# The experts of a mixture layer on 8 cores: two up products beside the choice, both halves of a product grouped, the last sums in two banks

**Trace summary.** How to read it: one execution, slowest core, us unless ns; L and a number is a source line. 1 busy time by engine, 2 the same in 40 slices (tenths; PEclk the granted TensorE clock), 3 DMA queues, 4 the chain that set the end, 5 groups by cost and what they waited for, 6 DMA issues and landing times.

```text
span 660.0 us, 7590 instructions; the slowest of 8 cores (654.4 to 660.0 us)
## 1 busy us (share of the span) xinstructions
PE 547.1 (83%) x2611; PEld 288.2 (44%) x2611; DVE 534.5 (81%) x566; ACT 490.5 (74%) x873; POOL 379.1 (57%) x188
## 2 busy tenths in 40 slices
PE   8988687768787898878776878799898998888986
PEld 3543343334342344334343434235697643433463
DVE  3788999999999577999999999954542655889745
ACT  5888879788984589887978898532366655999952
POOL 2799989699888167998989988903142000000000
PEclk9978888888889997888888888997799799989999
DMA  8156767966642005474472643100000120000000
GB/s 233 28 142 170 197 158 164 196 143 159 124 109 50 0 16 129 119 172 126 111 183 77 168 117 112 46 0 1 0 1 1 49 113 0 1 1 1 1 1 8
DMA packets 18325, 56.53 MB, mean 86 GB/s; under 512 B 3272, under 2 KB 5960, under 8 KB 18160
## 3 DMA queue, kind: packets, MB, share of 16 engines
q1 hardware_dynamic: 18288, 56.06, 34.5%
HBM read 45.40 MB, written 1.21 MB: 71 GB/s over the span
## 4 chain that ended last, share of the span: by engine, by line
ACT 40%; PE 38%; DVE 14%; issue 5%; POOL 3%; DVEq 0%; POOLq 0%; ACTq 0%
ACT fourth L789 18%; DVE prod L1138 7%; PE P_m L1578 5%; PE P_b L1578 5%; PE P_y L1462 4%; ACT P_b L811 4%; ACT P_m L811 3%; PE P_y L1828 2%; ACT spare L811 2%; ACT delta L1011 2%; PE P_b L1532 2%; ACT soft L1011 2%; PE P_c L1462 2%; ACT spare L1011 2%; ACT fourth L1011 2%
## 5 line engine op out<-in xcount | busy, mean ns | idle before, releaser
L789 ACT ACTIVATE fourth<-padded,b_turned 128x128 f32<-128x128 f32 x464 | 143.3, 388 | 11.4 <-PE P_b L1578 11.4
L605 POOL TENSOR_TENSOR prod<-prod,spare 128x1024 f32<-128x1024 f32 x44 | 103.1, 2365 | 12.8 <-DVE prod L1138 12.8
L1578 PE MATMUL P_m<-shared_weights,fourth 128*128 128x128 f32 x256 | 46.4, 339 | 61.7 <-ACT fourth L789 61.7
L1138 DVE TENSOR_TENSOR_SCAN prod<-spare,P_m 128x1024 f32<-128x1024 f32 x32 | 73.0, 2282 | 8.9 <-ACT spare L811 5.6
L1462 PE MATMUL P_y<-state,shared_weights 128*64 128x512 f32 x288 | 74.0, 631 | 4.8 <-DVE state L1148 4.4
L1578 PEld LDWEIGHTS P_m<-shared_weights,fourth 128*128 128x128 f32 x256 | 37.2, 175 | 90.6 <-ACT fourth L789 85.8
L1138 DVE TENSOR_TENSOR_SCAN state<-P_m,fourth 128x1024 f32<-128x1024 f32 x32 | 72.6, 2268 | 4.6 <-issue 3.2
L1138 DVE TENSOR_TENSOR_SCAN prod<-spare,P_b 128x1024 f32<-128x1024 f32 x32 | 72.4, 2262 | 0.7 <-PE P_b L1578 0.7
L1138 DVE TENSOR_TENSOR_SCAN state<-P_b,nrm 128x1024 f32<-128x1024 f32 x32 | 72.5, 2267 | 0.0
L1148 DVE TENSOR_TENSOR state<-state,P_c 128x1024 f32<-128x1024 f32 x60 | 69.8, 1206 | 0.4 <-PE P_c L1462 0.4
L1462 PE MATMUL P_y<-prod,shared_weights 128*64 128x512 f32 x288 | 68.8, 595 | 0.0
(11 more groups left out here) (353 smaller groups left out, 1083.9 us busy)
## 6 DMA issues: line engine op xcount, KB each, us to landing
spare<-bc_store SPq DMA_DIRECT2D x88, 256.0 KB, 4.3
fourth<-bc_store SPq DMA_DIRECT2D x44, 256.0 KB, 4.4
soft<-soft SPq DMA_DIRECT2D x18, 256.0 KB, 5.5
shared_weights<-in_shared_w SPq DMA_DIRECT2D x15, 239.5 KB, 6.2
lqhk<-delta SPq DMA_DIRECT2D x12, 256.0 KB, 5.5
delta<-gate_store SPq DMA_DIRECT2D x4, 512.0 KB, 7.0
delta<-delta SPq DMA_DIRECT2D x6, 256.0 KB, 6.8
delta<-in_pick_w SPq DMA_DIRECT2D x1, 1024.0 KB, 11.0
```

Of the source, the lines that this page charges most:

```text
L605: last = nc.gpsimd.tensor_tensor(place(pair, dh), place(pair, dh), slots[load % 3], ALU.mult)
L789: last = nc.scalar.activation(to, du, ACT.Identity, scale=b_turned[:, kk // 2, n:n + 1])
L1138: nc.vector.tensor_tensor_scan(place(pair, dh)[:, back], decay[:, back], drive[:, back], 0.0, ALU.mult, ALU.add).then_inc(scanned.sem, 1)
L1578: last = nc.tensor.transpose((P_m, P_b)[dh][:, b * 128:b * 128 + 128], turned_drive[:, dh, b * 128:b * 128 + 128], sw("ident"))
```

**Timings so far.**

| | us |
|---|---|
| median of 3 timed runs (lowest to highest) | 662.26 (659.55 to 662.54) |
| profiled execution, its own time | 663.07 |
| its span | 660.0 |
| TensorE busy / VectorE busy / ScalarE busy in the span | 547.1 / 534.5 / 490.5 |
| TensorE busy, 519.7 to 525.8 | 6.06 of 6.10 |
| TensorE busy, 525.8 to 534.6 | 8.80 of 8.80 |
| TensorE busy, 534.6 to 554.3 | 19.70 of 19.70 |
| VectorE / ScalarE busy, 534.6 to 554.3 | 10.44 / 11.43 |

**Computes.**

```python
def _L2_ffn_ref(x, Wr, br, ln_g, ln_b, W1, b1, W2, b2):   # x: 1024 tokens of 64 channels per core
    logits = xt @ Wr + br                                  # 8 experts
    probs = jax.nn.softmax(logits, axis=-1)
    top_p, top_idx = jax.lax.top_k(probs, 2)
    weights = top_p / top_p.sum(axis=-1, keepdims=True)
    ...
    xe = xn[None, :, :] * ln_g[:, None, :] + ln_b[:, None, :]
    h = jax.nn.gelu(jnp.einsum('end,edh->enh', xe, W1) + b1[:, None, :], approximate=False)
    y = jnp.einsum('enh,ehd->end', h, W2) + b2[:, None, :]
    ...
    out = (weights[:, :, None] * sel).sum(axis=1)
...
t = t + _L2_attn_ref(_ln_t(t), ...)
t = t + _L2_ffn_ref(_ln_t(t), ...)        # this stage
t = t + _L3_attn_ref(_ln_t(t), ...)
t = t + _L3_ffn_ref(_ln_t(t), ...)
```

**Patch.** ScalarE takes the Gelus of expert 0 before it copies the transposed weights. VectorE computes the second part of x_parts before the choice rather than behind it. TensorE does up(0, 0), up(0, 1) and up(1, 0) before the transposes, and four of the idle products (keep_warm(4)) are gone; the four others stay in a helper of their own. From then on both halves of up(e + 2) stand together, and both halves of down(e), which is now one function. The down products put the first and second term (r) into the two banks of P_y and the token halves (h) into the two sets of 64 partitions. The last sums are four additions of 128x256 instead of four of 64x512, and the centering product of the next norm waits for two and four of them instead of for all four.

```diff
--- before.py
+++ after.py
@@ -971,9 +971,10 @@
                 nc.scalar.copy(x_parts[rows, h, :], normed2[rows]).then_inc(x_one.sem, 1)
             top_exp_act(top_expert, E2)
             nc.scalar.preload_act_table_set("gelu_and_others")
-            top_turn_act(top_expert)
             act.wait_ge(folded.sem, 1)
             for e in range(E2):
+                if e == 1:
+                    top_turn_act(top_expert)
                 for h, part in enumerate(halves):
                     act.wait_ge(up_mm.sem, up_mm.at(0, 2 * e + h + 1))
                     if e >= 2:
@@ -1360,14 +1361,14 @@
                 dve.wait_ge(expert_rs.sem, 2 * h + 2)
                 nc.vector.tensor_tensor(normed2[:, part], P_m[:, n_ffn.banks[h]], expert_root[:, part],
                                         ALU.mult).then_inc(expert_out.sem, 1)
-            dve.wait_ge(cleared.sem, WEIGHTS)
-            top_choose(top_expert, E2, sw("br").unsqueeze(1).broadcast_to([128, TB, E2]), TOP2)
-            top_weights(top_expert, E2)
             for h, rows in enumerate(own):
                 dve.wait_ge(expert_out.sem, expert_out.at())
                 dve.wait_ge(x_one.sem, h + 1)
                 nc.vector.tensor_tensor(x_parts[own[1 - h], h, :], normed2[rows], x_parts[rows, h, :],
                                         ALU.subtract).then_inc(x_two.sem, 1)
+            dve.wait_ge(cleared.sem, WEIGHTS)
+            top_choose(top_expert, E2, sw("br").unsqueeze(1).broadcast_to([128, TB, E2]), TOP2)
+            top_weights(top_expert, E2)
             for h, part in enumerate(halves):
                 dve.wait_ge(top_expert.tr.sem, h + 1)
                 nc.vector.tensor_copy(wT[96:96 + E2, part], P_m[96:96 + E2, part]).then_inc(plain_wT.sem, 1)
@@ -1384,13 +1385,13 @@
                     nc.vector.tensor_tensor(
                         gated[e % 2][:, :, part], hidden[:, 2 * (e % 2):2 * (e % 2) + 2, part],
                         weights[:, part].unsqueeze(1).broadcast_to([128, 2, HALF]), ALU.mult).then_inc(gate_out.sem, 1)
-            for h, part in enumerate(halves):
-                dve.wait_ge(down_mm.sem, down_mm.at(0, 2 * E2 - 1 + h))
-                for j, hidden_rows in enumerate(own):
-                    if j:
-                        dve.wait_ge(ffn_out.sem, ffn_out.at(0, 2 * h + 1))
-                    nc.vector.tensor_tensor(X[own[h]], X[own[h]], P_y[hidden_rows, part],
-                                            ALU.add).then_inc(ffn_out.sem, 1)
+            dve.wait_ge(down_mm.sem, down_mm.at())
+            for i, piece in enumerate(n_add.pieces):
+                for r in range(2):
+                    if r:
+                        dve.wait_ge(ffn_out.sem, ffn_out.at(0, 2 * i + 1))
+                    summed_up = P_y[:, r * HALF + piece.start:r * HALF + piece.stop]
+                    nc.vector.tensor_tensor(X[:, piece], X[:, piece], summed_up, ALU.add).then_inc(ffn_out.sem, 1)
 
 
             norm_dve(n_add, normed)
@@ -1737,11 +1738,14 @@
                                             start=True, stop=True)
                 last.then_inc(f.mm.sem, 1)
 
-            def top_turn_pe(f):
+            def top_wait_pe(f):
 
                 for j in range(2, TOP_STEPS - 3, 3):
                     pe.wait_ge(f.dve.sem, f.dve.at(f.turn, j))
                     keep_warm(1)
+
+            def top_turn_pe(f):
+
                 pe.wait_ge(f.dve.sem, f.dve.at(f.turn))
                 for t in range(f.blocks):
                     last = nc.tensor.transpose(P_m[:, f.at[t]:f.at[t] + 128],
@@ -1844,7 +1848,7 @@
             norm_pe(n_ffn, X[:], attn_out, 4, 0, warm=5, bank=P_c)
             pe.wait_ge(n_ffn.out.sem, n_ffn.out.at(n_ffn.turn))
             top_pe(top_expert, normed, E2, "Wr")
-            keep_warm(4)
+
             def up(e, h):
 
                 if e:
@@ -1866,34 +1870,38 @@
                     pe.wait_ge(plain_wT.sem, h + 1)
                 half(P_m, pick[:, e, :], wT_parts, halves[h]).then_inc(w_mm.sem, 1)
 
-            def down(e, h):
-                pe.wait_ge(gate_out.sem, gate_out.at(0, 2 * e + h + 1))
+            def down(e):
+                pe.wait_ge(gate_out.sem, gate_out.at(0, 2 * e + 2))
                 for r in range(2):
-                    last = half(P_y[own[r]], sw("W2", (2 * e + r) * C, C), gated[e % 2][:, r, :], halves[h],
-                                start=e == 0, stop=e == E2 - 1)
-                last.then_inc(down_mm.sem, 1)
-
+                    for h in range(2):
+                        last = nc.tensor.matmul(P_y[own[h], halves[r]], sw("W2", (2 * e + r) * C, C),
+                                                gated[e % 2][:, r, halves[h]], start=e == 0, stop=e == E2 - 1)
+                last.then_inc(down_mm.sem, 2)
+
+            pe.wait_ge(weights_ready.sem, W1_TWO)
+            for h in range(2):
+                up(0, h)
+            top_wait_pe(top_expert)
+            up(1, 0)
             top_turn_pe(top_expert)
-            pe.wait_ge(weights_ready.sem, W1_TWO)
-            for e in range(2):
-                for h in range(2):
-                    up(e, h)
-                    if e == 0 and h:
-                        for half_tokens in range(2):
-                            spread_e(0, half_tokens)
+            up(1, 1)
+            for h in range(2):
+                spread_e(0, h)
             for e in range(E2):
-                for h in range(2):
-                    if e + 1 < SPREAD:
+                if e + 2 < E2:
+                    for h in range(2):
+                        up(e + 2, h)
+                if e + 1 < SPREAD:
+                    for h in range(2):
                         spread_e(e + 1, h)
-                    if e + 2 < E2:
-                        up(e + 2, h)
-                    down(e, h)
+                down(e)
                 if e == 1:
                     for h in range(2):
-                        half(P_y[own[h]], sw("b2"), wT[96:96 + E2], halves[h], start=False, stop=False)
-
-
-            norm_pe(n_add, X[:], ffn_out, 4, 0)
+                        nc.tensor.matmul(P_y[own[h], halves[0]], sw("b2"), wT[96:96 + E2, halves[h]],
+                                         start=False, stop=False)
+
+
+            norm_pe(n_add, X[:], ffn_out, 2, 2)
             pe.wait_ge(n_add.out.sem, n_add.out.at(n_add.turn))
             def keys(i):
                 nc.tensor.matmul(P_b[:, halves[i]], sw("Wv", i * 128, 128), normed, start=True, stop=True).then_inc(pair_in.sem, 1)
@@ -1971,6 +1979,7 @@
             pe.wait_ge(n_lat.out.sem, n_lat.out.at(n_lat.turn))
             top_pe(top_lat, normed_mine, E3, "gate")
             keep_warm(4)
+            top_wait_pe(top_lat)
             top_turn_pe(top_lat)
 
             def spread_w(j):
```

**Outcome.** The kernel needs nearly the same time, 0.39% less.

Over 21 runs of each kernel the changed one takes 658.81 us (median) against 661.21 us. The ratio is 0.9961, with a 95% interval of 0.9952 to 0.9971: 1.9 to 3.2 us less, best 2.6 us. The profiled execution took 657.93 us with a span of 656.1 us (before: 663.07 and 660.0). Ratios, and means over runs, leave out the runs in which the cores of one die showed a lower granted clock and the time was some per cent longer, here two of each kernel (672.98 to 679.5 us).

What follows compares the result with a forecast made beforehand. TensorE was taken to bound the stage, with VectorE's choice ahead and four sums behind. Terms 1.1 + 1.3 + 0.9 = 3.3 us, nearly 5 with an early full clock; 3.7 taken, so 658.6 us, range 655.5 to 662.0.

Steps and rivals of the forecast that it cites:

- the new last sums: End of the stage: four sums at about 0.42 us each, norm starting after two, begun 0.9 us later; net gain 0.9 us.
- The grouping of both halves of a product: Up and down products: half the changes between the kinds remain, saving 0.35 us for an expert, 1.3 us behind expert 1.
- the steady part: Middle of the stage: a half every 2.14 us; each change between up and down products costs TensorE about 0.2 us.
- The start: Around the choice: three up products replace idle ones, transposes near 520.5 instead of 518.6; lead 1.1 us after expert 1.
- The strongest way to the other side: Clock stays at half beyond the transposes, some 10 us of products up to expert 1 double; kernel about 666 us.
- the likeliest case: Whole kernel: faster by over 0.5%, chance 0.54; within 0.5% had 0.38, slower 0.08.

**Why the prediction was right or wrong.**

**The main cause of the gain is the new last sums.** The stage, from the first product of the logits to the first product of the keys behind the experts, as a mean of the eight cores, went from 50.45 to 48.36 us, and the part behind the down products brings 1.48 of these 2.09 us. With the old sums put back alone, the changed kernel had a stage of 51.14 us, and the whole gain was gone (ratio to the kernel before 0.9994). I had forecast a net 0.9 us: four sums at 0.42 us each instead of 0.71 and a norm that starts after two of them, less 0.9 us because they can no longer start ahead of the last down products. The sums took 1.66 us together, as estimated. On the three cores of the kernel before whose clock stayed full, the part behind the products went from 6.24 to 5.18 us, 1.06 us. The term was mis-sized because of a thing I had not looked for: on the other five cores TensorE was granted half clock in the norm behind the old sums, and that part took 6.8 to 7.1 us. This makes the other 0.42 us of the mean, and it rests on one profiled execution of each kernel. Core 0 of the kernel before, a timeline and a window (the granted clock is the 0.50), and a window of core 6 of the changed kernel:

```profile
547.90 2.84 DVE L1392 TENSOR_TENSOR X<-X,P_y 64x512 f32<-64x512 f32 x4 [1.07 <-PE P_y L1462]
...
550.80 1.82 PE L1723 MATMUL P_m<-X,shared_weights 128*128 128x256 f32 x4 [2.09 <-DVE X L1392]
```

```profile
551.50:553.50 2.00, 2.00 (x6) 1.25 (x5) 0.00 (x0) 0.77 (x2) 0.00 (x0) 0.50 0.00 0
```

```profile
553.30:555.30 2.00, 1.85 (x7) 0.96 (x7) 0.72 (x2) 0.79 (x3) 0.00 (x0) 1.00 0.00 0
```

With the new sums no core fell to half clock there; with the old ones behind the grouped down products all eight did (8.17 us). The centering products ran at half clock on all eight cores where TensorE had stood idle 2.94 us in front of them and on none where it had stood 0.98 us. At 2.09 us, with the old sums and single halves, the clock fell during them on five of eight cores in the kernel before and on none of eight in the one with the new start alone; what decides it there stays open.

The Trainium skill, "TensorE: Matmul & The Clock Gate", section "What's actually happening", says that the clock of the array has only a half and a full level and is set by how busy the array has been. The traces agree: the centering products took 1.13 us at a granted clock of 1.00, behind 2.09 us of idle time (the new start alone), and 2.08 us at 0.50, behind 2.94 us (the old sums alone).

**The grouping of both halves of a product: right in its size, but a wait that I had not seen took most of it.** I forecast 0.35 us for an expert and 1.3 us behind expert 1. Measured, an expert takes 3.93 us instead of 4.28, and the part from the first up product of expert 4 to the last down product went from 20.63 to 19.20 us, 1.43 us less, in the kernel with a third buffer for the gated units. In the kernel as changed it went only to 20.27 us, 0.36 us less. The step that failed is the steady part, which took TensorE to have no gap up to the last down product, as in the kernel before. The down products of an expert now report both halves together at their end, so VectorE's multiplication for expert 7, which writes into the buffer that they read, can start only when all down products of expert 5 are done. It takes 2.36 us, and the down products of expert 6 cover only part of that (1.89 us, begun 0.3 us earlier). TensorE stands idle 0.85 us ahead of the last products. The third buffer took the gap away and 1.07 us with it.

The Trainium skill, "TensorEngine Tiling (Array Packing)", section "Key Properties", says that a change of tiling mode drains the array. The rows fit this: up products use 128x128 tiles and down products 128x64, and halving the changes between them saved 0.35 us for an expert. The experiments don't separate this from other costs of the change, such as loading other weights.

**The start (up products beside the choice): forecast 1.1 us, measured 0.25 us.** Parts of the mechanism were right: the choice ended 1.58 us later (I had said about 1), the idle products at half clock and the up product held the transposes back. They came at 10.0 us behind the first product of the logits, and I had expected about 10.6. The step that failed is the start time of the old kernel: the timeline I read is of the slowest core, the one of eight with a long half-clock stretch. There the old start was at its worst: transposes 8.7 us behind the logits, against 7.0 to 7.3 on the seven others. Core 6 of the kernel before, one of the seven:

```profile
508.19 1.95 PE L1736 MATMUL P_y<-shared_weights,zgate 128*128 128x8 f32 x16 [0.99 <-DVE zgate L1186]
...
515.22 1.04 PE L1747 MATMUL P_m<-shared_weights,padded 128*128 128x128 f32 x8
```

Like against like, the changed kernel reaches expert 4 1.5 us earlier at a long stretch, more than the 1.1 I had worked out, and 0.7 us earlier at a short one, where I had expected nearly 3 at full clock. But it also makes the long stretch common, 6 cores of 8 instead of 1, and that costs each of them about 0.9 us. The profiled runs point to the idle time of TensorE, 0.8 to 1.2 us, between the logits and the first up product, which waits for the second part of x_parts. With one idle product in that gap only one core of eight had the long stretch, against 26 of 40 in the five kernels with the gap. Of the stretches that began 1.49 to 1.91 us behind the first product of the logits, all 16 were long in kernels with the gap and none of 15 in kernels without it. With the gap filled the stage fell by 0.88 us to 47.48, though the mean core span of the timed runs did not follow (654.54 against 654.64 us).

The start also does not stand alone. In an otherwise old kernel, with single halves, it gave a stage of 50.59 us against 50.45 and a time ratio of 0.9991 (0.9975 to 1.0008), and expert 4 began 0.55 us later than before: at a long stretch the lead was 0.8 us instead of 1.5, at a short one (one core only) there was none. So the lead needs the grouped products too; why, no run here shows.

**The time.** I gave 658.6 us and 658.81 was measured, but this agreement is partly chance. The terms were 1.1, 1.3 and 0.9 us, the parts measured 0.25, 0.36 and 1.48. The sum of my terms was 3.3 us, I took 3.7 without a reason, and the gain is 2.6 us (1.9 to 3.2); the kernel before ran at 661.2 us over 21 runs and not at the 662.26 of its first three, and this 1.05 us hid most of what the gain fell short of the forecast. I also held a gain over 0.5% to be the likeliest case, and the ratio 0.9961 lies just within 0.5%. The strongest way to the other side was half clock beyond the transposes and 666 us. The clock did stay at half longer on most cores, but it was back before the transposes, the idle time came ahead of the first up product and not while ScalarE copies weights, and the price was 0.9 us on those cores, not 7.

**What to carry to other kernels.**

Before the start of a stage is priced from a timeline, look at the same stretch on all cores: one core's granted clock there may be the exception. When signals of two halves are merged into one, walk through the last rounds and ask who waits for the second half; here a double buffer that had been enough became a gap of 0.85 us, and a third buffer gave it back. Short idle times of TensorE ahead of a chain of products can cost twice, once as a wait and once as clock: with the old sums put back, a wait of 2.94 us instead of 0.98 made the part behind the products 2.99 us longer, and one idle product in a gap of 0.8 to 1.2 us, which left the first up product where it was, shortened the profiled stage by 0.88 us.

**What the runs showed of the hardware.**

In the choice, the half-clock stretch of a core lasted 3.4 us (3.41 to 3.42) or 6.8 us (6.82 to 6.83), or did not occur; nothing between was seen on 64 core traces. In the five kernels with the new start and the gap, 26 of 40 cores had the long one; in the two with the old start 3 of 16; with the gap filled 1 of 8. Which of the two it was went with when the clock fell, counted from the first product of the logits. With the gap, all 26 stretches that began at 1.35 to 1.91 us were long, and all 14 that began at 3.86 to 4.30 us were short. Without it (the old start, or the gap filled), the 4 that began at 1.36 to 1.43 us were long, and the 15 that began at 1.49 to 1.90 us were short, as was one at 4.07 us. So the idle time did not bring on the early fall, which came ahead of it, but went with a late return of the clock. A fall as late as 3.86 us was seen only with the new start. When the clock falls on a core is not settled by these runs; cores of one run that execute the same instructions differ.

Apart from the clock the stage is very regular: in each kernel the part from the first up product of expert 4 to the last down product had the same length on all eight cores to 0.01 us.
